# Layer 2: the inverse head norms spread by products of rounded parts, and the sums' step two slots earlier

## The edit

The step "sums" of layer 2 goes from slot -11 to slot -13; "spread" stays at -10. VectorE writes behind the reciprocal a rounded copy of it (fp32r) and what the rounding left; the four products of full precision become eight, of the low and the high part with the 0/1 matrix rounded to fp32r, summed in PSUM. GpSimd rounds the 0/1 matrix once, in place, ahead of the layer's first unit. The parts lie in TMP beside the inverses, where the squares were.

```diff
-        {"H": -19, "T": -18, "q": -16, "q end": -15, "k": -14, "k end": -14, "sums": -11, "spread": -10, "split": -7,
+        {"H": -19, "T": -18, "q": -16, "q end": -15, "k": -14, "k end": -14, "sums": -13, "spread": -10, "split": -7,
...
+    head_spread_r = under("head_spread_r", [P, 2 * CC, P])
     head_spread = sb("head_spread", [P, 2 * CC, P])
...
+    inverse_parts = under("inverse_parts", [P, 4, S])
     TMP = sb("tmp", [P, 2, CC, S])
...
     NT = TMP[:, 0, 0, :]
+    NT_HIGH, NT_LOW = inverse_parts[:, 1, :], inverse_parts[:, 2, :]
...
         def spread_inverses(u):
+            if u == 2 * B:
+                pe.wait_ge(*pool_step.at("spread rows"))
             pe.wait_ge(*dve_step.at("inverse", u))
             for n, kind in enumerate(("q", "k")):
                 ps = bank(kind + "2", u)
                 for c in range(CC):
-                    mm = product(ps[:, c, :], head_spread[:, n * CC + c, :], NT, start=True, stop=True)
+                    heads_at = head_spread_r[:, n * CC + c, :]
+                    pe.matmul(ps[:, c, :], heads_at, NT_LOW, start=True, stop=False)
+                    mm = pe.matmul(ps[:, c, :], heads_at, NT_HIGH, start=False, stop=True)
                 mm.then_inc(*bank_filled(kind + "2", u))
...
             elif step == "sums":
                 dve.wait_ge(*act_read.at("sums", u))
-                dve.reciprocal(NT, NT).then_inc(*dve_step("inverse", u))
+                then(dve.reciprocal(NT, NT))
+                then(dve.tensor_copy(NT_HIGH, NT))
+                dve.tensor_tensor(NT_LOW, NT, NT_HIGH, ALU.subtract).then_inc(*dve_step("inverse", u))
...
             elif step == "H":
+                if u == 2 * B:
+                    pool.wait_ge(small_in, 16 * len(SMALL))
+                    pool.tensor_copy(head_spread_r[:, :, :], head_spread[:, :, :]).then_inc(*pool_step("spread rows"))
                 pool.wait_ge(*pool_step.at("x", u - B))
```

## What the kernel has to compute

```python
def _rms(x, w):
    return x * jax.lax.rsqrt(jnp.mean(x * x, axis=-1, keepdims=True) + EPS) * w
B, T, C = x.shape
h = _rms(x, n1_w)
heads = lambda w_: (h @ w_.T).reshape(B, T, HEADS, HD).transpose(0, 2, 1, 3)
q = _rms(heads(wq), qn_w)
k = _rms(heads(wk), kn_w)
v = heads(wv)
scores = jnp.einsum('bhqd,bhkd->bhqk', q, k) * HD ** (-0.5)
...
```

## The kernel as it stood

| | us |
|---|---|
| median of 3 runs | 1470.98 |
| lowest, highest | 1465.18, 1472.85 |
| the profiled execution: time, span | 1469.47, 1467.7 |
| busy: TensorE matmul, VectorE, ScalarE, GpSimd | 1359.2, 1019.4, 864.3, 569.2 |

### One profiled run, no edit

How to read it: one execution, slowest core, us unless ns; L and a number is a source line. 1 busy time by engine, 2 the same in 40 slices (tenths; PEclk the granted TensorE clock), 3 DMA queues, 4 the chain that set the end, 5 groups by cost and what they waited for, 6 DMA issues and landing times. The chain is left out here.

```text
span 1467.7 us, 39515 instructions
## 1 busy us (share of the span) xinstructions
PE 1359.2 (93%) x16185; PEld 978.7 (67%) x16188; DVE 1019.4 (69%) x2424; ACT 864.3 (59%) x1405; POOL 569.2 (39%) x743
## 2 busy tenths in 40 slices
PE   8999989999989999999999999988999888859997
PEld 5677656666656768678687776755555554438997
DVE  4577777766776556566564554686789999657796
ACT  1355666666656566554655656455557777537674
POOL 4146775532241111242322311341234544433666
PEclk9799999999989999999999999999999999879999
DMA  8588887756342303301011020143777544024451
GB/s 157 89 149 180 148 169 116 133 112 89 48 71 26 46 3 59 46 10 45 3 45 45 2 52 4 51 106 95 122 182 126 96 83 82 24 77 176 143 194 53
DMA packets 100290, 126.80 MB, mean 86 GB/s; under 512 B 7900, under 2 KB 90099, under 8 KB 97552
## 3 DMA queue, kind: packets, MB, share of 16 engines
q1 hardware_dynamic: 96496, 118.84, 40.0%
q0 software_dynamic: 2032, 4.24, 0.9%
q10 hardware_dynamic: 1584, 1.20, 0.3%
HBM read 51.10 MB, written 9.51 MB: 41 GB/s over the span
## 5 line engine op out<-in xcount | busy, mean ns | idle before, releaser
L1027 ACT ACTIVATE probs<-eslot 128x1024 f32<-128x1024 f32 x188 | 192.5, 1024 | 102.1 <-PE eslot L740 101.0
L1606 POOL TENSOR_SCALAR_AFFINE_SELECT probs<-probs 128x512 f32<-128x512 f32 x128 | 82.7, 647 | 305.6 <-ACT probs L1025 305.2
L711 PE MATMUL mslot<-stack 48*128 48x256 f32 (+2 forms) x1110 | 166.4, 335 | 15.1 <-DVE mx L1269 6.9
L711 PEld LDWEIGHTS mslot<-stack 48*128 48x128 f32 (+1 forms) x1110 | 99.3, 189 | 103.3 <-issue 74.2
L1269 DVE TENSOR_REDUCE mx<-mslot 128x4 f32<-128x1024 f32 x88 | 107.5, 1222 | 72.3 <-PE mslot L711 70.9
L1252 DVE TENSOR_REDUCE mx_blocks<-mslot 128x3 f32<-128x384 f32 x214 | 114.8, 554 | 57.6 <-PE mslot L711 43.9
L1025 ACT ACTIVATE probs<-eslot 128x512 f32<-128x512 f32 (+1 forms) x256 | 111.6, 490 | 46.7 <-PE eslot L740 44.2
L1539 POOL TENSOR_SCALAR ave<-amv 128x2 f32<-128x2 f32 x64 | 23.5, 367 | 289.9 <-DVE amv L1170 249.5
L740 PE MATMUL eslot<-stack 50*128 50x256 f32 (+1 forms) x1264 | 126.6, 277 | 8.7 <-ACT probs L1027 3.4
L755 PE MATMUL bank<-probs,v 128*32 128x256 f32 (+1 forms) x2048 | 124.4, 361 | 1.7 <-POOL probs L1606 1.0
L549 PE MATMUL bank<-slot_rows_sb,l 128*32 128x256 f32 x2048 | 113.8, 380 | 0.0
(11 more groups left out here) (297 smaller groups left out, 3606.8 us busy)
## 6 DMA issues: line engine op xcount, KB each, us to landing
stack<-split SPq DMA_DIRECT2D x192, 256.0 KB
w<-in_w SPq DMA_DIRECT2D x16, 1024.0 KB, 6.1
stack<-split SPq DMA_DIRECT2D x96, 128.0 KB
slot_rows_sb<-in_proj SPq DMA_DIRECT2D x15, 256.0 KB, 4.9
slot_rows<-hTf SPq DMA_DIRECT2D x4, 650.0 KB, 5.0
slot_rows_sb<-slot_rows SPq DMA_DIRECT2D x4, 650.0 KB, 5.2
expert_rows<-slot_rows SPq DMA_DIRECT2D x8, 260.0 KB, 2.8
hT<-in_xT SPq DMA_DIRECT2D x8, 256.0 KB, 9.7
```

The costliest lines, as they stand in the source:

```text
L711: mm = pe.matmul(ps[:, first:first + m], queries(u, h, k)[:, qt * P:(qt + 1) * P], keys(u, h, k)[:, 0:m], start=clear, stop=clear or qt == ...
L1027: e = act.activation(PR[:, k, :, :, :].rearrange("p a k q -> p (a k q)"), ps[:, :, :, :].rearrange("p a k q -> p (a k q)"), ACT.Exp, scale ...
L1606: pool.affine_select(diagonal, diagonal, [[0, 2 * TT], [1, P]], ALU.is_ge, 0.0, base=0, channel_multiplier=-1)\
```

## Expected

The prediction took TensorE to bound layer 2's stretch; 7.2 us from faster products plus 7.5 us of vanished wait, less 4 us for maxima and 1.5 us for squares, gave about 9 us: 1471 to 1462 us, range 1454 to 1471.

## Timing with the edit

The kernel now needs 1.6% more time.

The changed kernel takes 1493.51 us (median of 4 runs, 1487.31 to 1500.57), the kernel before beside it 1468.08 us: a ratio of 1.0164, 95% interval 1.0133 to 1.0195. (The ratios in this text are estimated over all runs of both kernels and differ a little from the quotient of the medians.) That is slower by about 24 us, where the forecast was 1462 us and faster; it lies outside the forecast's range. The profiled execution took 1487.31 us, with a span of 1485.6 us.

The account below looks back on a forecast made before the run.

Parts of the forecast that it names:

- the sum: The forecast's total over layer 2's units: 7.2 + 7.5 - 4 - 1.5, about 9 us saved, 1471 to 1462 us.
- 4 us of waits for maxima: First units of layer 2: half of the recovered 7.5 us returns as TensorE waiting for row maxima, 4 us lost.
- 1.5 us for squares: First units of layer 2: earlier sums wait for unready squares, up to 0.2 us a unit, 1.5 us in all.
- Eight products of rounded parts save TensorE 0.90 us a unit: Spreading of the inverses: eight products take 0.94 us instead of 1.84, saving 7.2 us in eight units.
- The wait of 7.5 us before the spreading vanishes: TensorE's idle time for the reciprocal should vanish with two more slots between sums and spreading, 7.5 us at most.
- VectorE's added 0.7 us lies mostly in its slack: Rounding copy and subtraction behind each reciprocal: about 0.7 us a unit, 6 us in all, mostly in VectorE's slack.
- a 40 us window: Last window shown of layer 2: TensorE busy for all 40 us, VectorE for 22.45, so TensorE was taken to bound it.
- VectorE still stands for the root, and the maxima queue behind both: Layer's first units: VectorE waits for ScalarE's root, then works 1.75 us on the reciprocal; row maxima wait behind both.
- The adverse case: Squares stop TensorE and VectorE's block delays maxima in every unit, 1.5 and 1 us each: 1484 us; chance of slower 0.07.

## Afterwards

### Why the prediction was wrong

**The main cause.** The changed kernel takes 1.0164 of the time of the one before. The change makes VectorE, which works through its queue in order, stand for ScalarE's root in a slot where the residual sum and the row maxima of the units ahead lie behind it, and makes the block that it then works off longer. With the reciprocal and the two new instructions moved two slots later on VectorE alone, and nothing else touched, the wait for the root went from 19.2 us to 0.0 and the time from 1.0164 to 0.9978 of the kernel before. The two halves of the change each cost by this queue: the move alone 1.0082, the rounded parts alone, in the old slot, 1.0062. With full-precision products, sums and root moved but the reciprocal left two slots behind them, it was 0.9988. The Trainium skill, PSUM — Partial Sum Buffer, section "Engine vs sequencer instructions", says that the queues of ScalarE, VectorE and GpSimd are strictly first in, first out; by that rule, what is ready behind a waiting instruction waits too, and the trace agrees (scores finished at 424.3 us had their maxima read from 429.00 us).

**The two halves against the sum.** For the move the sum had 7.5 us of vanished wait, less 4 us of waits for maxima, less 1.5 us for squares: 2 us gained. Measured by itself, the move lost 0.8%, about 12 us. For the rounded products the sum had 7.2 us gained and VectorE's added work nearly free. Measured by themselves, they lost 0.6%, about 9 us. So two terms failed: the 4 us for VectorE's block in its new place, and the near zero for the work added to it. The 1.5 us for squares was not needed: ahead of the sums' products TensorE stood for 0.5 us in all, and not for the squares.

**"Eight products of rounded parts save TensorE 0.90 us a unit" was right as a pace and wrong as a gain.** Undisturbed the eight start 0.12 us apart, as forecast. But with the waits for the root gone, the kernel with them (0.9978, 0.9952 to 1.0003) cannot be told from the one with full-precision products (0.9988, 0.9970 to 1.0007), and in the mixture's units both need 62.5 us a unit. There a profile with the rounded products shows 1.45 us from the first product to the next work (517.92 to 519.37 us), with a wait of 0.35 us for ScalarE in it; with full-precision products it is 1.72 us (515.08 to 516.80 us). Of the 0.90 us forecast 0.27 us is left, and the later wait for a bank that VectorE frees grows from 0.7 to 0.9 us. In the layer's first units TensorE waits for VectorE's longer block, 3.2 us in place of 1.2 us. That TensorE was busy for the whole of a 40 us window hid how short the slack of the others was.

**"The wait of 7.5 us before the spreading vanishes" was right; that half of it would stay saved was wrong.** It came back, and more: between 300 and 480 us TensorE waited 8.9 us for the row maxima at one line and 2.6 us at another, 3.1 us for the residual and 3.7 us for the bank of the sums that ScalarE had not read.

**"VectorE's added 0.7 us lies mostly in its slack" is one of the two steps that failed.** The size was nearly right: 294 and 425 ns, with the hand-overs 0.79 us a unit, about 6 us in all. Its price was not: these instructions alone, their results unused, in the old slot, made the kernel slower by 1.0% (1.0054 to 1.0149), about 15 us. They lie in a chain that TensorE already waited for, so their full length counts where there was a wait: in that run the wait before the spreading products grew from 7.5 to 12.8 us, the wait for the banks behind them from 2.3 to 5.4 us, and the products themselves, at a lower granted clock (0.91 instead of 0.96), from 17.6 to 22.0 us of busy time. They open a wait where there was none: with the rounded parts alone, in the old slot, TensorE waited for them by 0.4 us in a unit of the mixture, and later for 2.2 us instead of 1.0 us for the bank that VectorE's multiplication frees, behind the router's many small instructions. A busy share of 22.45 us in 40 says nothing of such a chain.

**"VectorE still stands for the root, and the maxima queue behind both" was seen and put at 4 us; its size is the other step that failed.** The move alone lost about 12 us where the sum had it gain 2, and moving VectorE's part of it back took the loss away. What was missed is what lies in the new slot: the residual sum with its statistics, 1.7 us, came ahead of the step in the old order and behind it in the new one, so that in one unit TensorE stood for 4.06 us. The adverse case was named, with 1484 us and a small chance, but it was spread over every unit; the runs showed it in the first units of the layer alone, 17.3 us between units 13 and 19, and hardly a change in the gap behind unit 20.

**The clock made it dearer, which the sum left out.** Busy time of the engines (TensorE, its weight loads, VectorE, ScalarE, GpSimd) and TensorE's granted clock over 300 to 480 us, in the changed kernel:

```profile
300.00:480.00 180.00, 150.51 (x1678) 103.02 (x1670) 124.28 (x272) 107.43 (x177) 47.83 (x73) 0.91 0.42 63
```

and in the kernel before:

```profile
300.00:480.00 180.00, 164.48 (x1992) 111.63 (x1996) 126.42 (x279) 114.69 (x188) 49.25 (x75) 0.96 0.42 64
```

TensorE was busy for less of the stretch and had a granted clock of 0.91 instead of 0.96, so it spent more of the time at 1.2 instead of 2.4 GHz. After its wait of 4.06 us, between 429.5 and 437 us, the granted clock was 0.54, and the eight products took 1.67 us over seven steps instead of 0.82. How much of the 24 us is clock and how much waiting was not separated; no run held the clock fixed.

**What stays open.** The profiled execution of the changed kernel shows 17.8 us of the loss; its median is 6 us longer, and no trace shows where. With the chain taken off VectorE's head, neither form is faster than before by a measurable amount, although most of the 7.5 us is gone. With the sums in their new place both wait 3.7 us in the mix for the sums' bank and 1.8 us for ScalarE's read of a mixed output; these are of the size of what is missing, but no run took them away.

### What to carry to other kernels

Before moving a step earlier on an in-order engine, list what its queue holds between the old and the new place, and when the step's operand arrives: a step that waits charges its wait to all of it. Move the producers early and the waiting consumer late; here this turned 1.6% slower into no loss. Work added behind an operation that another engine already waits for is on the path, however idle its engine looks.

### What the runs showed of the hardware

- A load of an activation table took 1.28 us, and the root started 1.30 us after the load's start. The Trainium skill, ScalarE: Activation LUTs, section "What ACT_TABLE_LOAD costs", gives about 1283 ns for the load and about 1380 ns of draining with it, 2.66 us a switch. The first figure agrees; the second is not seen here. In ScalarE's timeline of the changed kernel the exponentials ahead end at 393.46 us and the root starts at 394.78 us, so the switch takes 1.32 us:

```profile
392.59 0.87 ACT L1032 ACTIVATE probs<-eslot 128x512 f32<-128x512 f32 x2 [1.97 <-PE bank L762]
393.48 1.28 ACT L1106 ACT_TABLE_LOAD   x1
394.78 0.47 ACT L1106 ACTIVATE tmp<-bank,eps_col 128x256 f32<-128x256 f32 x1
```

- VectorE's reciprocal of 128x256 took 1753 ns, a rounding copy of the same tile 294 ns and a subtraction 425 ns.
- Two VectorE instructions of 0.79 us a unit with their hand-overs, 6 us in all, cost about 15 us of the kernel's time where TensorE already waited for the instruction ahead of them.
- Products of 128x256 in two rounded parts started 0.12 us apart undisturbed, and 0.24 us apart where TensorE's granted clock was 0.54.
